# Ternary weights rounded to 8 bits, gate weights prepared inside the first tiles, and another order of work in the stream

**Profiler page.** One profiled execution on the slowest core, in us unless ns is written; L12 is line 12 of the kernel. 1 busy time (PEld: TensorE's weight loads), 2 busy tenths in 40 slices (PEclk: granted clock), 3 DMA queues, 4 the chain that ended last, 5 costly groups with the idle time before them and its releaser, 6 DMA issues.

```text
span 4854.4 us, 69585 instructions; the slowest of 8 cores (4844.1 to 4854.4 us)
## 1 busy us (share of the span) xinstructions
PE 4397.3 (91%) x25223; PEld 2345.9 (48%) x25223; DVE 3044.4 (63%) x4110; ACT 2630.8 (54%) x2885; POOL 769.2 (16%) x1413
## 2 busy tenths in 40 slices
PE   3418999999999999999999999999999999999999
PEld 2403555555555555555555555555555554444444
DVE  5606666666666666666666666666666666566664
ACT  3314565565556566565565656656556665444443
POOL 0002111111111111111111111111111111111111
PEclk9759999999999999999999999999999999999999
DMA  7331222222222322222222222232222221111110
GB/s 245 114 115 52 79 79 83 92 79 83 92 87 90 98 83 79 92 83 79 90 85 92 92 95 79 79 96 79 79 96 83 92 86 37 40 39 37 35 35 27
DMA packets 108228, 397.30 MB, mean 82 GB/s; under 512 B 11224, under 2 KB 11376, under 8 KB 107760
## 3 DMA queue, kind: packets, MB, share of 16 engines
q1 hardware_dynamic: 107888, 392.85, 24.9%
HBM read 287.94 MB, written 104.86 MB: 81 GB/s over the span
## 4 chain that ended last, share of the span: by engine, by line
PE 77%; ACT 14%; issue 4%; DMA 2%; DVE 2%; SPq 1%; DVEq 0%; ACTq 0%
PE f_pm L505 32%; PE f_po L584 29%; PE aux L687 9%; ACT f_q2T L489 5%; PE aux L483 3%; ACT g_ar L715 2%; ACT f_h L523 1%; PE aux L754 1%; PE aux L665 1%; ACT L715 1%; SPq L56 1%; ACT f_sqj L535 1%; ACT L697 1%; ACT g_sq L719 1%; PE p_q L219 1%
## 5 line engine op out<-in xcount | busy, mean ns | idle before, releaser
L584 PE MATMUL f_po<-w2T,f_q2T 128*128 128x512 fp8e4 x8192 | 1835.3, 379 | 73.3 <-ACT f_q2T L489 73.3
L505 PE MATMUL f_pm<-w1T,f_q1T 128*128 128x512 fp8e4 x8192 | 1833.9, 380 | 4.7 <-ACT f_q1T L489 4.7
L584 PEld LDWEIGHTS f_po<-w2T,f_q2T 128*128 128x128 f16 x8192 | 789.6, 98 | 1005.3 <-issue 131.9
L505 PEld LDWEIGHTS f_pm<-w1T,f_q1T 128*128 128x128 f16 x8192 | 791.5, 98 | 892.8 <-issue 9.8
L523 ACT ACTIVATE f_h<-f_h 128x1024 f32<-128x1024 f32 x512 | 541.6, 1058 | 785.6 <-DVE f_h L518 785.2
L518 DVE SCALAR_TENSOR_TENSOR f_h<-f_pm,f_col,f_b1c 128x1024 f32<-128x1024 f32 x512 | 655.3, 1280 | 470.8 <-PE f_pm L505 467.2
L528 DVE TENSOR_REDUCE f_col<-f_h 128x1 f32<-128x1024 f32 x512 | 622.8, 1216 | 202.4 <-ACT f_h L523 192.6
L451 POOL TENSOR_TENSOR f_xb<-f_xb,f_b2c 128x1024 f32<-128x1024 f32 x128 | 301.9, 2358 | 1466.2 <-DVE f_xc L448 1466.2
L687 PE MATMUL aux<-g_xnB,g_w 128*128 128x256 bf16 x4096 | 470.6, 273 | 53.6 <-ACT g_bi L701 53.3
L598 DVE SCALAR_TENSOR_TENSOR f_xb<-f_po,f_col,f_xb 128x1024 f32<-128x1024 f32 x128 | 164.0, 1281 | 527.6 <-PE f_po L584 430.5
L535 ACT ACTIVATE f_sqj<-f_h 128x2048 bf16<-128x2048 f32 x256 | 487.0, 1902 | 0.2
(11 more groups left out here) (85 smaller groups left out, 3170.3 us busy)
## 6 DMA issues: line engine op xcount, KB each, us to landing
g_w<-wg SPq DMA_DIRECT2D x256, 512.0 KB, 4.2
p_ring<-L_ffn_w SPq DMA_DIRECT2D x80, 512.0 KB, 6.8
f_xb<-L_attn_x SPq DMA_DIRECT2D x64, 512.0 KB, 5.6
xs<-f_xb SPq DMA_DIRECT2D x64, 512.0 KB, 2.9
g_xg<-xs SPq DMA_DIRECT2D x32, 1024.0 KB, 6.4
xs<-g_xg SPq DMA_DIRECT2D x32, 1024.0 KB, 6.0
f_xb<-xs SPq DMA_DIRECT2D x64, 512.0 KB, 5.2
y<-f_xb SPq DMA_DIRECT2D x64, 512.0 KB, 2.7
```

Of the source, the lines that this page charges most:

```text
L505: a = put("tensor", lambda t, k=k, hf=hf, o=o: t.matmul(pm[i][:, hf * 512:(hf + 1) * 512], q1T[n % 2][:, k * 128:(k + 1) * 128], w1T[:, o: ...
L584: a = put("tensor", lambda t, fc=fc, h=h: t.matmul(po[:, h * 512:(h + 1) * 512], q2T[:, fc * 128:(fc + 1) * 128], w2T[:, fc * D + h * 512: ...
```

**Old kernel.**

- time before, median of 3 runs: 4927.53 us (4858.03 to 5032.66)
- profiled execution's own time: 4855.96 us
- its span: 4854.4 us
- TensorE (PE) busy: 4397.3 us, 91% of the span
- VectorE (DVE) busy: 3044.4 us, 63%
- ScalarE (ACT) busy: 2630.8 us, 54%
- GpSimd (POOL) busy: 769.2 us, 16%
- the chain that ended last, by engine: PE 77%, ACT 14%, issue 4%, DMA 2%, DVE 2%

**Task.**

```python
# x: (16, 4096, 1024); w1: (4096, 1024); w2: (1024, 4096); Wa, Wx: (1024, 1024)
def act_quant(x):
    scale = 127.0 / clip(max(abs(x), axis=-1, keepdims=True), 1e-05)
    return clip(round(x * scale), -128.0, 127.0) / scale
def weight_quant(w):
    scale = 1.0 / clip(mean(abs(w)), 1e-05)
    return clip(round(w * scale), -1.0, 1.0) / scale
def bitlinear(x, w, b):
    return act_quant(rmsnorm(x)) @ weight_quant(w).T + b
def ffn(x):
    return bitlinear(gelu(bitlinear(x, w1, b1)), w2, b2)
def attn(x):
    rt, it = sigmoid(x @ Wa.T + ba), sigmoid(x @ Wx.T + bx)
    a = exp(-8.0 * softplus(-Lam) * rt)
    b = sqrt(1.0 - a * a) * (it * x)
    return scan(h = a * h + b)            # along the sequence
x = x + 0.5 * ffn(layernorm(x))
x = x + attn(layernorm(x))
x = x + 0.5 * ffn(layernorm(x))
```

**Modification.** The ternary step multiplies a chunk by its scale into 8-bit integers, transposes pairs of bytes as 16-bit words, and takes the sign (or a clip to -1 and 1) in the eviction, in place of two comparisons and two sets of matmuls. Eight chunks of w1 are kept in the memory of w2T, so none of w1 is loaded twice. The gate weights are prepared by `gate_piece` in the first four slots, and the load, statistics and transpose of the first tile are recorded (`early`) before the ternary step of w2. In the stream, the gate buffers go from two to three, `t2(pre, 0)` comes before `quant1(nxt)`, `square(cur, 0)`, `t1(nxt)` and `quant2` move, the gates are recorded in groups of 3, 3 and 2, the square root is a function of its own (`g_root`), and two of the four output transposes come one slot later. The two phases share one block, with a wait for the end of the weights (`fence`) ahead of each engine's next instruction. Tiles of the last block may start one slot later than before.

```diff
+    def fence(self, toks):
+
+        self.entry = {e: list(toks) for e in ENGINES}
+
     def queue(self, eng, fn, sem, n, waits):
-        waits = [w for w in waits if w is not None]
+        waits = [w for w in list(waits) + self.entry.pop(eng, []) if w is not None]
...
-                    def ternary(i, ld, sw, t_s, n, dst):
-                        b = n % 2
-                        put("vector", lambda v: v.tensor_scalar(
-                            gt[b][:], ring[i][:], sw[:], 0.5, op0=ALU.mult, op1=ALU.is_gt),
-                            waits=[ld, t_s, st.get("tmm%d" % b)])
-                        t_q = put("vector", lambda v: v.tensor_scalar(
-                            lt[b][:], ring[i][:], sw[:], -0.5, op0=ALU.mult, op1=ALU.is_lt))
-                        slot_free[i] = t_q
-                        for k in range(8):
-                            sl = slice(k * 128, (k + 1) * 128)
-                            o = k // 2 * 256 + k % 2
-                            pick = slice(o, o + 255, 2)
-                            put("tensor", lambda t, sl=sl, pick=pick: t.matmul(
-                                pq[b][:, sl], gt[b][:, pick], ident_b[:],
-                                start=True, stop=False),
-                                waits=[t_q, t_nid, t_c, st.get("tev%d" % b)] if k == 0 else [])
-                            t_m = put("tensor", lambda t, sl=sl, pick=pick: t.matmul(
-                                pq[b][:, sl], lt[b][:, pick], nident[:],
-                                start=False, stop=True))
-                        st["tmm%d" % b] = t_m
-                        src = pq[b][:].rearrange("p (k c) -> p k c", k=8)
-                        if n % 4 == 3:
-                            t_e = put("vector", lambda v: v.tensor_copy(
-                                dst, src, saturate=False), waits=[t_m])
-                        else:
-                            t_e = put("scalar", lambda s: s.copy(dst, src, saturate=False),
-                                      waits=[t_m])
-                        st["tev%d" % b] = t_e
...
-                    def gate_w(i, ld, n, dst):
-                        b = n % 2
-                        t_q = put("vector", lambda v: v.tensor_copy(gt[b][:], ring[i][:]),
-                                  waits=[ld, st.get("tmm%d" % b)])
-                        slot_free[i] = t_q
-                        for k in range(8):
-                            sl = slice(k * 128, (k + 1) * 128)
-                            t_m = put("tensor", lambda t, sl=sl: t.transpose(
-                                pw[b][:, sl], gt[b][:, sl], ident_b[:]),
-                                waits=[t_q, st.get("wev%d" % b)] if k == 0 else [])
-                        st["tmm%d" % b] = t_m
-                        g = n % 4
-                        st["wev%d" % b] = put("scalar", lambda s: s.copy(
-                            stage[g][:], pw[b][:]), waits=[t_m, st.get("stage%d" % g)])
-                        st["stage%d" % g] = dma("sWA" if g % 2 == 0 else "sWB", dst,
-                                                stage[g][:],
-                                                [st["wev%d" % b],
-                                                 st.get("stage%d" % ((g + 2) % 4))])
...
-                    for g, src in enumerate((wa_in, wx_in)):
-                        for c in range(8):
-                            i, ld, _ = fetch(src, c, 0)
-                            gate_w(i, ld, n, wg[c, :, g * D:(g + 1) * D])
-                            n += 1
...
+                buf = [r[:] for r in ring]
+                buf += [w2T[:, i * 4096:(i + 1) * 4096].bitcast(F32) for i in range(8)]
...
+                def ternary(i, ld, sw, t_s, n, dst, on_vector):
+                    b = n % 4
+                    t_q = put("vector", lambda v: v.tensor_single_scalar(
+                        t8[b][:], buf[i], sw[:], op=ALU.mult),
+                        waits=[ld, t_s, st.get("tmm%d" % b)])
+                    slot_free[i] = t_q
+                    words = t8[b][:].bitcast(BF16)
+                    for k in range(4):
+                        t_m = put("tensor", lambda t, k=k: t.transpose(
+                            pq[b][:, k * 128:(k + 1) * 128],
+                            words[:, k * 128:(k + 1) * 128], ident_b[:]),
+                            waits=[t_q, t_c, st.get("tev%d" % b)] if k == 0 else [])
+                    st["tmm%d" % b] = t_m
+                    src = pq[b][:, 0:512].bitcast(I8).rearrange("p (k c i) -> p k i c", k=4, i=2)
+                    out = dst.rearrange("p (k i) c -> p k i c", i=2)
+                    if on_vector:
+                        t_e = put("vector", lambda v: v.tensor_scalar(
+                            out, src, 1.0, -1.0, op0=ALU.min, op1=ALU.max,
+                            saturate=False), waits=[t_m])
+                    else:
+                        t_e = put("scalar", lambda s: s.activation(
+                            out, src, AF.Sign, saturate=False), waits=[t_m])
+                    st["tev%d" % b] = t_e
...
+                held = {}
+                for c in range(32):
+                    held[c] = load_to(NB + c, rows1(c)) if c < 8 else fetch(rows1(c))[:2]
+                    abs_sum(*held[c], c)
+                dma("sC", ident_f[:], id_f_in)
+                dma("sC", ident_b[:], id_b_in)
+                for i, vin in enumerate((lam_in, ba_in, bx_in)):
+                    dma("sC", vec8[i][:], vin.rearrange("(c p) -> c p", p=128))
+                t_c = sch.tok("sC")
+                t_s1 = mean(0, sw1, wM1, 1.0 / 127.0, 0)
+                n = 0
+                held2 = {}
+                for c in list(range(8, 32)) + list(range(8)):
+                    ternary(*held[c], sw1, t_s1, n, dst1(c), n % 8 == 7)
+                    held2[n] = fetch(rows2(n))
+                    abs_sum(*held2[n][:2], 32 + n)
+                    n += 1
...
+                early()
+                t_s2 = mean(32, sw2, wM2h, 0.5 / 127.0, 1)
+                late = [c for c in range(32) if issued[0] - held2[c][2] < NB]
+                again = [c for c in range(32) if c not in late]
+                for c in late:
+                    ternary(*held2[c][:2], sw2, t_s2, n, dst2(c), n % 3 == 2)
+                    n += 1
+                    if again:
+                        e = again.pop(0)
+                        held2[e] = fetch(rows2(e))
+                        late.append(e)
+            return [sch.tok(s) for s in ("sT", "sV", "sS")]
...
-                if not due and n3 < n_tiles and i >= 5 + 3 * (n3 // 2) + 5 and n3 < n1:
+                if not due and n3 < n_tiles and i >= 5 + 3 * (n3 // 2) + 6 and n3 < n1:
...
+                    def gate_fetch(u):
+                        src, c = (wa_in, wx_in)[u // 8], u % 8
+                        gate_prep["load%d" % u] = dma(
+                            "sH%d" % (u % 6), raw[u % 6], src[c * 128:(c + 1) * 128, :],
+                            [gate_prep.get("load%d" % (u - 6)), gate_prep.get("cast%d" % (u - 6))])
+
+                    def gate_piece(u):
+
+                        i = next_aux()
+                        h = u % 2
+                        a = put("vector", lambda v: v.tensor_copy(half16[h], raw[u % 6]),
+                                waits=[gate_prep["load%d" % u], gate_prep.get("tr%d" % (u - 2))])
+                        gate_prep["cast%d" % u] = a
+                        out = aux[i][:].bitcast(BF16)
+                        for k in range(8):
+                            b = put("tensor", lambda t, k=k: t.transpose(
+                                out[:, k * 128:(k + 1) * 128],
+                                half16[h][:, k * 128:(k + 1) * 128], ident_b[:]),
+                                waits=[a] + aux_free[i] if k == 0 else [])
+                        gate_prep["tr%d" % u] = b
+                        e = put("scalar", lambda s: s.copy(staged[h], out),
+                                waits=[b, gate_prep.get("wg%d" % (u - 2))])
+                        aux_free[i] = [e]
+                        gate_prep["wg%d" % u] = dma(
+                            "sWA" if h == 0 else "sWB",
+                            wg[u % 8, :, u // 8 * D:(u // 8 + 1) * D], staged[h],
+                            [e, gate_prep.get("wg%d" % (u - 2))])
+                        gate_prep["scan0"] = gate_prep["scan1"] = a
+                        gate_prep["gates"] = b
+                        if u + 6 < 16:
+                            gate_fetch(u + 6)
...
+                    def g_weights(t, c):
+                        i = (8 * t + c) % NW
+                        wg_load[i] = dma(("sWA", "sWB", "sWC")[i], gw[i][:], wg[c],
+                                         [wg_free[i], wg_load[i], gate_prep["wg14"],
+                                          gate_prep["wg15"]])
...
+                    def g_root(t, h):
+                        last = G[t].get("b0") if h == 1 else g_before(t).get("b1")
```

(186 more changed lines are left out.)

169 lines of the change are left out of this document (15 added, 154 removed).

**Outcome.** Run time went down by 6.7%.

The changed kernel takes 4536.11 us, against 4893.15 us before; the ratio is 0.9335, with a 95% interval of 0.9308 to 0.9362. Some executions of most kernels here are disturbed by a lower clock on some cores; the ratios leave these out, a kernel with a single undisturbed execution is given by that one, and without them the kernel goes from about 4858 us to 4534 to 4537 us, a gain of some 320 us.

What follows compares the result with a forecast made beforehand. The prediction took TensorE to bound the stream of 128 tiles, after a weight phase in which it barely works. Sum: 4855 - 200 - 85 + 10, about 4580 us, range 4500 to 4690.

Steps and rivals of the forecast that it cites:

- 200 us for an earlier start: Weight phase before the stream: the stream should start near 175 us in place of 378, about 200 us earlier.
- 85 us for shorter waits in the stream: Stream of tiles: of 158 us of TensorE waits, 85 counted as gained, the rest as passed on to other waits.
- 10 us lost to the gate weights in the first tiles: First four tiles: casts, transposes and evictions of the gate weights add perhaps 10 us.
- first tile's preparation: Before the stream: the first tile's load, statistics and transpose (355 to 378 us) move under the weight work.
- one chunk at a time: Gate weights before the stream: each through load, cast, transpose, eviction and store, filling most of 235 to 355 us.
- eight loads fewer: Weight phase: eight reloads of the first matrix go; 72 loads took until 157 us, 64 should end by 130 to 140.
- The second matrix's step: Ternary step of the second matrix: 32 VectorE passes and 11 VectorE evictions, some 37 us, with 21 ScalarE evictions beside them.
- the right three waits: TensorE waits in the stream: 53 us for gate evictions, 53 for transposed activations, 40 for output adds; each loses its cause.
- The other side: 96 mixed slots: new ScalarE and VectorE order holds an mm1 or mm2 buffer some 3 us each; 4860 us; slower 0.01.

**Why the prediction was right, and where its parts were off.**

The forecast of 4580 us (4500 to 4690) counted 200 us for an earlier start, 85 us for shorter waits in the stream, and 10 us lost to the gate weights in the first tiles. Measured: the first streamed matmul starts 194 us earlier, the first four tiles take 33 us more, and the rest of the stream 160 us less; the kernel takes 4536 us. The mechanism was right and the start was sized well. The other two terms were both far too small, with opposite signs, so that the total comes as near as 44 us is in part luck. One cause inside the 200 us is not borne out.

**Main cause: the weights' work in front of the stream, and TensorE's waits in it.** The first gives 194 us, of which 33 are paid back in the first tiles; the second gives 160. Read along the two chains, the 194 us are 120 us for the gate weights, 28 us for the earlier end of the second matrix's sums (157.1 to 128.6), 28 us for its ternary step, and 17 us for the first tile's preparation. That preparation was forecast to move under the weight work; 8.7 us of it, from 128.6 to 137.3 us, still stand between the sums and the step. The gate weights cost 120 us not by their work: with their loads recorded ahead of their stores in the kernel before, and nothing else changed, it took 4768.1 us, 90 us less. One queue issued the transfers in order, and each load stood behind a store that waited for an eviction. The forecast had read this as one chunk at a time, and rightly took the whole stretch as removable.

**The 10 us for the gate weights in the first tiles were too few.** From the first streamed matmul to the first matmul of the fifth tile it takes 143.0 us, against 109.6 before. The 33 us are what the gate weights' transposes take: TensorE waits 22.3 us ahead of them, and they run for 11.1 us. Of the waits 16.3 us are for VectorE's casts; VectorE itself is idle ahead of these for only 0.8 us, so they stand behind its work for the first tiles. The forecast priced the work and not the waits that it brings to TensorE. So moving the preparation gave 120 us in one place and cost 33 in another, 87 us net: no more than the 90 us that the order of the loads alone gave.

**The step that isn't borne out: eight loads fewer as the cause of earlier sums.** The forecast took 72 loads until 157 us and concluded that 64 would end by 130 to 140. They ended at 128.6. But with the eight loads still saved and the old ternary step put back, the sums ended at 172.1 us, later than before. So fewer loads by themselves don't bring the earlier end; the 8-bit step is needed for it. With its transposes and its eviction it is worth 70 us in all (4606.3 us without it), 43 in this stretch and 26 in the second matrix's own. Whether the 8-bit step would do without the eight saved loads is not shown: no run loads them again with it, and at the 241 GB/s that the changed kernel moves from 58 to 130 us their 4.2 MB would take some 17 us, an estimate, of the 28 us gained here. The second matrix's step was forecast at 37 us and took 47: a VectorE eviction stands behind the multiplication of its own chunk, and VectorE waits some 0.9 us for the transposes each time, 10.2 us in all.

**The term that was mis-sized: 85 us of the stream's 158 us of waits.** The forecast named the right three waits and why each would end, but counted nearly half of them as passed on to other waits. (The three that it names make 147 us; the 158 hold 11.5 us more of the output transposes, and none of what lies behind 4000 us.) Behind the fourth tile, TensorE's waits fell from 178 us to 38, and the time by 160. The order of the recurrence alone was worth 69 us (4605.5 us without it), and in that run the gate wait of 52.6 us and 44.5 us at the output transposes were back. The order of q2's transposes and the square was worth 158 us with the new recurrence (4694.6 us without it) and 52 us with the old one (4657.1 against 4605.5). They depend on each other: two output transposes of the recurrence now stand just ahead of mm2, the second matmul of a feed-forward tile, and need the two PSUM buffers that q2T's evictions free, so a late eviction is dearer there than before. With the square alone put back the kernel took 4570.2 us, 34 us more, and these transposes waited 2.1 us in each of 31 slots. With both orders put back, the part behind the fourth tile was still 49 us shorter than before, by the other moves of the stream together.

ScalarE's order is what makes these waits. With q2's transposes and the square in their places of before, q2T's first eviction starts at 2021.20 us, when the square that began at 2019.30 has ended, though its transposes had ended at 2015.3. The Trainium skill, "TensorE: Matmul & The Clock Gate", section "Architectural detail: the array is 16× 32×32, not 1× 128×128", calls the queues of ScalarE and VectorE "strict FIFO"; the trace agrees.

**The other side**, new waits of 3 us in each slot that mixes feed-forward and recurrence, didn't come: from 320 to 3700 us the longest wait is 2.2 us, and it comes once. With q2's transposes and the square in their places of before, waits of 0.5 and 2.1 us do come, in 30 slots from 400 to 3700 us, 78.8 us in all.

Not settled: how the 70 us of the ternary step divide between passes, matmuls, TensorE's clock and buffers; what the eight saved loads give; and how the 49 us of the other moves divide between the earlier transposes of q1, the four quantizations in one go, the third gate buffer and the later tiles of the last block.

**What to carry to other kernels.**

Where a stretch is idle on all engines and moves small chunks, look at the queue that issues the transfers: a load recorded behind a store waits for everything that the store waits for, and recording loads first can give back most of it without moving any work. Work that is moved under a busy engine is not free because it is small: count the waits that it brings there, between the same two instructions before and after. Ahead of the engine that bounds the kernel, an eviction that frees a shared buffer goes before work that nobody waits for soon, such as a sum of squares. Moves in such an order are not worth a fixed sum: undo them one at a time and together before crediting any of them.

**What was not expected of the hardware.**

A wait can cost more than its length. With q2's transposes and the square back in their places of before, TensorE's granted clock falls around the wait of 0.52 and 2.08 us (columns: stretch, its length, TensorE busy, granted clock, DMA share, GB/s):

```profile
2020.00:2030.00 10.00, 7.40 (x32) 0.83 0.00 0
2030.00:2040.00 10.00, 10.00 (x57) 1.00 0.26 105
```

A mean of 0.83 is part of the stretch at the lower level, 1.2 GHz, and the rest at 2.4. The four transposes after the wait took 1.08 us in place of 0.63, and 16 matmuls 4.62 us in place of 3.62. With the square alone back, a single wait of the same 2.08 us was followed by matmuls at 3.62 us, with a granted clock of 1.00 in nearly all of the stream: the length of one wait doesn't decide it. The Trainium skill, "TensorE: Matmul & The Clock Gate", section "Part 1: The HAM clock gate (the "warmup" mystery)", says that the lower level is the default and that activity lifts it; the first of these runs agrees, and the second shows a wait of that length without the fall.

The granted clock can also mislead where TensorE has worked little. The changed kernel's stretch from 160 to 200 us is given as 1.00, yet the first matmuls of the stream run there at half speed, by a timeline of 183.5 to 187 us:

```profile
184.19 3.15 PE L444 MATMUL f_pm<-w1T,f_q1T 128*128 128x512 fp8e4 x7 [1.26 <-ACT w2T L223]
```

Their weight loads, one for each matmul, start 0.43 us apart; at 512 columns that is 1.2 GHz. Later in the stream 16 such matmuls follow each other within 3.45 us, 0.22 us each. So nothing is said here on the changed kernel's clock in the weight phase.
